# One-hot tiles turned by one f32r matmul each against the unit matrix with the gates' parts beside it

### Which function is being tuned?

```python
x = x + gnn(layernorm(x), adj, W_seq, a1, a2, W_out, b_out)   # attention over a graph, 16 heads
h = layernorm(x)
scores = h @ Wg.T                                  # 8 experts
top, idx = top_k(scores, 2); probs = softmax(top)
gating = sum(one_hot(idx, 8) * probs[..., None], axis=-2)
hidden = silu(h @ W1[e].T) * (h @ W2[e].T)         # each expert, 512 -> 1024
expert_out = hidden @ W3[e].T                      # 1024 -> 512
x = x + sum_e gating[:, e] * expert_out[e]
```

### Which lines change?

The two transposes and two one-column matmuls per expert become two f32r matmuls. Each has a one-hot tile as the stationary operand and, as the moving one, 144 columns: the unit matrix (128), the high f32r part of the eight gates, and their low part. The results lie in one bank, 144 columns for each tile of rows. ScalarE sums the four gate numbers of each place (high and low, two tiles) with an accumulating activation, and copies the two turned tiles. VectorE makes the high and low parts of the gates in two more steps, and GpSimd copies the unit matrix twice.

```diff
+        unit_gates = keep("unit_gates", [P, RT, P + 2 * E], F32R, S)
+        four = keep("four", [P, RT, 2], F32, S)
...
+        unit_ok = sem("unit_ok")
...
-        GATED = 23
-        PLACED = 25
+        GATED = 25
+        PLACED = 27
...
+        def turned_oh():
+
+            return bank[5][:, 0:RT * (P + 2 * E)].rearrange("p (t c) -> p t c", t=RT)
...
                 gstep(nc.vector.tensor_tensor(gates[:], eq1[:], eq2[:], ALU.add))
+                gstep(nc.vector.tensor_copy(unit_gates[:, :, P:P + E], gates[:]))
+                gstep(nc.vector.tensor_tensor(unit_gates[:, :, P + E:], gates[:], unit_gates[:, :, P:P + E].bitcast(F32), ALU.subtract))
                 assert G[0] == GATED, G[0]
...
+            for t in range(RT):
+                nc.gpsimd.tensor_copy(unit_gates[:, t, 0:P], ident[:]).then_inc(unit_ok, 1)
             pool.wait_ge(x2_ok, 2 * RT - 1)
...
-                nc.scalar.copy(place_gate[:, e:e + 1], bank[5][:, R:R + 1]).then_inc(place_gate_ok, 1)
-                nc.scalar.copy(ohT[:, e % OHT_RING, :], bank[5][:, 0:R]).then_inc(ohT_ok, 1)
+                nc.scalar.activation(four[:], turned_oh()[:, :, P + e::E], ACT.Identity,
+                                     accum_out=place_gate[:, e:e + 1]).then_inc(place_gate_ok, 1)
+                nc.scalar.copy(ohT[:, e % OHT_RING, :].rearrange("p (t c) -> p t c", t=RT), turned_oh()[:, :, 0:P]).then_inc(ohT_ok, 1)
...
             def turn_oh(e):
                 pe.wait_ge(Xe_lo_ok, min(e + 2, HALVES))
+                if e == 0:
+                    pe.wait_ge(unit_ok, RT)
+                    pe.wait_ge(gate_dve, GATED)
                 for t in range(RT):
-                    last = nc.tensor.transpose(bank[5][:, t * P:(t + 1) * P], oh[:, e // EPG % 2, t, e % EPG, :].bitcast(F32),
-                                               ident[:])
-                for t in range(RT):
-                    last = mm(bank[5][:, R:R + 1], oh[:, e // EPG % 2, t, e % EPG, :].bitcast(F32), gates[:, t, e:e + 1],
-                              start=(t == 0), stop=(t == RT - 1))
+                    last = mm(turned_oh()[:, t, :], oh[:, e // EPG % 2, t, e % EPG, :], unit_gates[:, t, :], start=True, stop=True)
                 last.then_inc(ohT_raw, 1)
```

### What does the profiler show before the change?

The page is one execution under the profiler, slowest core; times in us unless marked ns, Lnnn a source line. Parts: engine busy times, 40 slices in busy tenths (PEclk is TensorE's granted clock), DMA queues, the critical chain, the costliest instruction groups (busy, mean ns, idle before and its releaser), DMA issues.

```text
span 370.7 us, 6222 instructions; the slowest of 8 cores (364.6 to 370.7 us)
## 1 busy us (share of the span) xinstructions
PE 348.9 (94%) x2190; PEld 287.6 (78%) x2190; DVE 312.8 (84%) x543; ACT 260.3 (70%) x487; POOL 134.9 (36%) x115
## 2 busy tenths in 40 slices
PE   7999999959999799999799899999999999999993
PEld 7996789948989678885554778888888888888882
DVE  3887289998999998898868799969899998989852
ACT  1734277977889899997168378948786868778730
POOL 1441122799997899999121910000000000000000
PEclk9988999998999989998968999999999999999999
DMA  7975200000001007730581779968999999999201
GB/s 190 294 114 31 44 3 0 2 0 16 20 15 27 14 18 200 203 110 0 155 297 60 269 267 318 342 256 285 306 314 318 310 327 320 309 317 312 116 2 64
DMA packets 18135, 60.80 MB, mean 164 GB/s; under 512 B 4257, under 2 KB 6321, under 8 KB 18098
## 3 DMA queue, kind: packets, MB, share of 16 engines
q1 hardware_dynamic: 15986, 59.81, 50.7%
q0 software_dynamic: 2112, 0.52, 2.5%
HBM read 61.36 MB, written 0.54 MB: 167 GB/s over the span
## 4 chain that ended last, share of the span: by engine, by line
PE 62%; DVE 16%; POOL 12%; issue 5%; DMA 2%; ACT 1%; DVEq 0%; POOLq 0%
PE bank L1322 12%; PE bank L1324 11%; PE bank L1323 11%; POOL mask L1065 10%; PE bank L1632 4%; PE bank L1382 3%; PE bank L1600 2%; DVE mask L627 2%; POOL uv L1072 2%; DVE uvf L579 2%; PE bank L1491 2%; DVE uvr L602 2%; DVE oh L788 2%; DMA w_raw<-ffn_w 2%; PE bank L1356 2%
## 5 line engine op out<-in xcount | busy, mean ns | idle before, releaser
L1065 POOL TENSOR_SCALAR mask<-s_bc,s_neg 128x256 uint8<-128x256 f32 x64 | 89.1, 1411 | 5.0 <-PE bank L1382 4.9
L680 DVE TENSOR_TENSOR up_lo<-w_raw,up_hi 128x1024 fp32r<-128x1024 f32 x62 | 77.0, 1243 | 6.4 <-ACT up_hi L1144 6.2
L1128 ACT ACTIVATE mask<-s_bc,s_big 128x256 fp8e5<-128x256 f32 x170 | 71.3, 498 | 5.3 <-PE bank L1382 5.3
L1144 ACT CAST up_hi<-w_raw 128x1024 fp32r<-128x1024 f32 x64 | 67.7, 1058 | 7.9 <-PE bank L1324 4.2
L1382 PE MATMUL bank<-uv,mask 128*128 128x198 bf16 x512 | 56.2, 256 | 7.2 <-DVE mask L627 4.7
L1382 PEld LDWEIGHTS bank<-uv,mask 128*128 128x128 fp8e5 x512 | 46.6, 100 | 19.4 <-issue 7.3
L1322 PE MATMUL bank<-up_hi,Xe_hi 128*128 128x512 f32 x128 | 51.2, 400 | 1.8 <-DVE Xe_lo L795 1.8
L1324 PE MATMUL bank<-up_hi,Xe_lo 128*128 128x512 f32 x128 | 50.3, 393 | 0.0
L1323 PE MATMUL bank<-up_lo,Xe_hi 128*128 128x512 f32 x128 | 50.3, 393 | 0.0
L1145 ACT CAST dn_hi<-w_raw 128x512 fp32r<-128x512 f32 x64 | 40.1, 627 | 0.0
L683 DVE TENSOR_TENSOR dn_lo<-w_raw,dn_hi 128x512 fp32r<-128x512 f32 x56 | 38.2, 683 | 0.0
(11 more groups left out here) (203 smaller groups left out, 696.1 us busy)
## 6 DMA issues: line engine op xcount, KB each, us to landing
w_raw<-ffn_w SPq DMA_DIRECT2D x64, 768.0 KB, 6.8
xall<-x SPq DMA_DIRECT2D x4, 512.0 KB, 7.0
xall<-x SPq DMA_DIRECT2D x2, 1024.0 KB, 15.4
s_bc<-s_rows SPq DMA_DIRECT2D x16, 128.0 KB, 3.3
w_seqT<-W_seqT SPq DMA_DIRECT2D x1, 1024.0 KB, 10.4
w_out<-W_out SPq DMA_DIRECT2D x1, 1024.0 KB
adj<-adjT POOLq DMA_DIRECT2D x4, 128.0 KB, 6.9
acc<-x SPq DMA_DIRECT2D x1, 512.0 KB
```

Source lines behind the costliest of these rows:

```text
L680: nc.vector.tensor_tensor(ul, raw_at(u)[:, 0:WUP], uh.bitcast(F32), ALU.subtract).then_inc(up_lo_ok, 1)
L1065: nc.gpsimd.tensor_scalar(mask[:, n % RING, k, :].bitcast(U8), s1_bc[:, h % S1_RING, :], s2_neg[:, BJ * b + k, h:h + 1], float(ONE8), ALU. ...
L1128: last = nc.scalar.activation(mask[:, n % RING, k, :], s1_bc[:, h % S1_RING, :], ACT.Relu, scale=BIG, bias=s2_big[:, BJ * b + k, h:h + 1], ...
L1144: nc.scalar.copy(uh, raw_at(u)[:, 0:WUP]).then_inc(up_hi_ok, 1)
```

### What were the times without the change?

| what | value |
|---|---|
| time, median of 3 runs | 372.46 us (372.03 to 372.52) |
| profiled execution, its own time | 372.4 us |
| its span, slowest core (0) | 370.7 us |
| spans of the cores | 364.6 to 370.7 us |
| PE busy | 348.9 us (94%) |
| DVE busy | 312.8 us (84%) |
| ACT busy | 260.3 us (70%) |
| POOL busy | 134.9 us (36%) |
| PE, share of the chain that ended last | 62% |

### Did it help?

Faster: a run takes 0.63% less time than it did.

The changed kernel takes 370.92 us (median of 20 runs), the kernel before 372.81 us in the same 20 rounds. The ratio is 0.9937, with a 95% interval of 0.9915 to 0.996: about 2.3 us less, faster than before beyond the interval. The two medians are 1.9 us apart; they take in a few slow runs, in which one die had a lower granted clock, and the ratio compares the mean times of the others. The forecast was 370.0 us, 2.5 us less than the 372.5 us that it started from.

A forecast was written before the change was run, and what follows sets the result against it. The prediction took TensorE to be the limit from 225 us. From 372.5 us it took off 3.1 for seven experts and added 0.4 for VectorE's steps, giving 369.8, leaned to 370.0 us; range 368.9 to 371.7.

The forecast's parts named there:

- the native pair: On TensorE, per expert: the two removed native f32 matmuls of one column cost 0.46 us of its queue.
- the new pair: On TensorE, per expert: two f32r matmuls of 144 columns take 0.23 us, replacing two transposes that cost 0.22.
- The rival: On TensorE: narrow f32r costs four times per column, pair about 0.5 us, gain 0.2 per expert, end near 371.5; no chance given.
- seven savings of 0.45: On TensorE, limiting from 225 us: 0.45 us gained per expert, first expert not counted, 3.1 us in all.
- two more VectorE steps: After the gates, about 0.2 us each, ahead of the gathered rows' two low parts: 0.4 us comes back.
- ScalarE's sum: On ScalarE: the longer gate sum fits in the 7 us free in the 20 us from 225.
- the way to a slower kernel: ScalarE loads tables twice per expert for Identity, holding TensorE about 1 us each: some 378 us; slower by over 0.2%: 0.07.
- The memory: Weight traffic at 328 GB/s could refuse the faster pace and give back a part; no size given.
- The forecast's own sum: Whole kernel: 372.5 - 3.1 + 0.4 = 369.8 us, before the lean to 370.0.
- brought down by 0.2: Whole kernel: forecast leaned from 369.8 to 370.0 us, as no row shows an f32r matmul under 256 columns.

### Why the forecast came out

The main cause of the 2.3 us is that TensorE no longer runs two native f32 matmuls of one column per expert. With those put back and everything else of the change kept, the stretch from VectorE's copy of the places to the last add took 168.7 us instead of 165.5, and the kernel 373.96 us instead of about 370.9. A "turn" below is the TensorE work that transposes an expert's two one-hot tiles and takes its gates.

**The forecast put the native pair at 0.46 us of TensorE's queue.** Right. From the start of a turn to the second matmul behind it took 0.91 us before and 0.45 after; the pair put back cost 3.23 us over seven experts, 0.46 each. That a native f32 matmul takes several passes is in the Trainium skill, page "FP8 and Floating Point Precision", section "TensorE Precision Notes", which counts four. No run here counts passes; the profile shows two matmul records and two weight loads for each, and one costs 0.22 us, twice a short f32r matmul (0.11).

**It put the new pair at 0.23 us, like the transposes that it replaces.** Right: 0.22 us. The rival, that an f32r matmul under 256 columns costs four times as much per column, did not come true. With 16 columns it took 0.11 us, with 144 columns 0.11, with 256 columns 0.12. Weight loads in a row of short matmuls start 0.11 us apart too, so the price looks like that of the load, though no run changed the load alone. With the transposes kept and the gates taken by f32r matmuls of 16 columns of their own, a turn cost 0.45 us instead of 0.22, and the stretch took 167.0 us, against 165.5 merged and 167.8 before. So half of what a turn saves comes from the native form, and half from merging the gates into the transposes' matmuls.

**It let TensorE set the pace from the second expert on, so that seven savings of 0.45 count: 3.1 us.** The count is right and the size too high. The first expert gained nothing: 18.5 us from its turn to the next, before and after. The seven turns did save 3.13 us, but from the second turn on the kernel gained only 2.70. The missing 0.44 us was a term that the forecast did not have: the other matmuls of each expert got slower. Of it 0.20 us lies in the gather matmuls (0.914 us for an expert's eight before, 0.953 after), 0.09 in those that bring rows back, and the rest is spread over the up- and down-projections. With the two new tiles placed so that all the others lay where they had been, 0.33 us of it came back; with 32 bytes of padding behind the new tiles only 0.03. So most of it hangs on where the tiles lie, and little on their place within 64 bytes. What remains, about 0.1 us, is open.

**It let two more VectorE steps give back 0.4 us.** Right in size: the first turn came 8.86 us after the copy of the places instead of 8.44. The route was told too narrowly. The forecast let them delay the low parts of the gathered rows alone. They also stand ahead of VectorE's test whether an expert has too many rows, and GpSimd begins its 12 us of splits after that; VectorE's one-hot steps for later experts, which take 1.1 us alone, take 5.3 beside them and end with them. The second turn follows 11.9 us after the end of the VectorE product behind these steps, and that product came 0.40 us later than before. With the two steps moved behind the low parts, the low parts came 0.42 us earlier, but the second step took 2.29 us, until a GpSimd split ended, the product came at the same time as without the move, and the kernel won nothing. With one more GpSimd step after the test the stretch grew by 0.37 us. So the way from the low parts to the second turn leads through VectorE's queue beside GpSimd. Which of the two delays would bind alone is not settled, since each run moved both.

**ScalarE's sum was to fit into its free time; Identity might have loaded tables.** The sum takes 0.39 us of records per expert (179 and 208 ns) instead of 0.17. No growth is traced to it; it could be in the 0.1 us that is open. There is no table load beyond the two of before, so the way to a slower kernel did not open. The memory did not hold the pace back either: in the 20 us from 225 TensorE was busy throughout, at 333 GB/s where it had been 328.

Together: 3.13 us won on seven turns and 0.04 on the stretch before them, less 0.42 given back at the start and 0.44 in the other matmuls, is 2.31 us; the stretch shows 2.32.

That 2.5 us were forecast and 2.3 measured is in part luck. The forecast's own sum was 2.7 us. It was brought down by 0.2 in case narrow f32r matmuls cost more, which they did not; what took the time instead was the 0.44 us in the other matmuls, which nothing in the forecast stood for.

### What carries over to other kernels?

Where TensorE is full, count short matmuls by their weight loads and not by their columns: sixteen columns that need the same stationary operand are nearly free beside a longer moving one, and a native f32 matmul of one column costs as much as two short f32r ones. A saving counts only in the stretches where its engine sets the pace; here the first expert's was lost. Before a small VectorE step is moved into "idle" time, look at what GpSimd does then. And a new tile moves the tiles behind it, which here cost 0.3 of the 3.1 us saved.

### What did the runs show of the hardware?

- An f32r matmul costs the queue 0.11 us at 16 and at 144 columns (half of a pair) and 0.12 at 256, at a granted clock of 1.00 (2.4 GHz).
- A native f32 matmul of one column makes two weight loads, 0.11 us apart, and costs 0.22 us.
- A VectorE step of 128 x 16 took 0.17 us, and 2.29 us beside GpSimd's splits, ending within 0.03 us of one of them. Four one-hot steps took 1.11 us alone and 5.3 beside them.
- With its tiles 1,184 bytes further on, the other matmuls of an expert took about 0.06 us more in 19.6 us; 0.05 of it went when the tiles were put back, and moving them by 32 bytes more changed almost nothing.
